# Two layers of attention and experts on 8 cores: one gate and up product for layer 1's shared expert, three-pass down projections in the two middle expert stretches

### Which function is being tuned?

```python
x = _layernorm(x + _L0_attn_ref(x, ...))
x = _layernorm(x + _L0_ffn_ref(x, ...))   # 2 shared experts, 8 routed (top 2), hidden size 256
x = _layernorm(x + _L1_attn_ref(x, ...))
x = _layernorm(x + _L1_ffn_ref(x, ...))   # 1 shared expert, 32 routed (top 8), hidden size 64

# _L1_ffn_ref, after the router has filled combine (tokens x experts):
def body(acc, expert):
    wg, wu, wd, w = expert
    h = jax.nn.silu(flat @ wg.T) * (flat @ wu.T)
    return (acc + w[:, None] * (h @ wd.T), None)
out, _ = jax.lax.scan(body, jnp.zeros_like(flat), (expert_gate, expert_up, expert_down, combine.T))
shared = jax.nn.silu(flat @ shared_gate_w.T) * (flat @ shared_up_w.T) @ shared_down_w.T
out = out + shared
```

### What does the change do?

`THREE_PASS` gets four tiles of the second stretch and seven of the third. Their high halves are made by ScalarE, the low halves of the second stretch by VectorE and those of the third by GpSimd. High halves of the two middle stretches wait for the attention scores that use the same buffers. Layer 1's shared expert has its gate and up weights in one stationary tile of 128 rows: one three-pass product instead of two, gate values in partitions 0 to 63, up values in 64 to 127. The tanh, both VectorE products and the down projection of that tile work on 64 partitions. The ring of product banks counts one place less in the stretches of layer 1. The orders of all engines are new (fewer `F` on TensorE, more `H` on ScalarE and `L` on VectorE and GpSimd, and other places for most letters).

```diff
-THREE_PASS = ((5, 7, 9, 11, 13, 15, 17, 19), (), (), (1, 3, 5, 7, 9, 11, 13, 15))
+THREE_PASS = ((5, 7, 9, 11, 13, 15, 17, 19), (7, 9, 11, 13), (3, 5, 7, 9, 11, 13, 15), (1, 3, 5, 7, 9, 11, 13, 15))
+def merged(n):
+
+    i, t = phase_of(n)
+    return PHASES[i][0] == 1 and t == 0
+
...
 POOL_ORDER = (
-    "mXmXmWWWWWAWnnnWWnWWnWFFFFFWWFFBFFFFFFXFFFXWCWWFWFFWFCCCCCWCCCCFCCFCWCCCFFCFWFFCFFFFFDFFWFDFDDDDFFDD"
-    "FDDFDDDDDDDFFFDFFFFFFNFFFFFFFFFFFFFFN"
+    "mXmXmWWWWWAWnnnWWnWWnWFFFFFWWFFBFFFFFFFFFWCWFFFFFFWWCCCFCFCCWCCCCCCFCCWCFCFFCFFFFDFFFWFFFXXDWFDDDDDD"
+    "FDFDDDDDDLDDWFLLFFDLLFFFFLLFFFFFFFNFFFFFFFFFN"
 )
...
+        def by_pool(n):
+
+            return phase_of(n)[0] == 2
...
-                        held = 2 * t + r - len(F_RINGS[i])
+                        elif merged(n):
+                            continue
+                        held = place(i, t, r) - len(F_RINGS[i])
                         if held >= 0:
-                            pe.wait_ge((s_ready, h_ready)[held % 2], FIRST_TILE[i] + held // 2 + 1)
+                            before, half = product_at(i, held)
+                            pe.wait_ge(h_ready if half or merged(before) else s_ready, before + 1)
...
-                        pe.wait_ge(hid_lo_ready, k + 1)
+                        pe.wait_ge(pool_lo_ready if by_pool(n) else hid_lo_ready, low_halves_ready(n))
...
-                    nc.tensor.matmul(F_ACC[:], ffn_dn[layer][:, down_cols(layer, t)], hid[:, n % HELD, :],
+                    k = slice(0, L1_HID if merged(n) else P)
+                    nc.tensor.matmul(F_ACC[:], ffn_dn[layer][k, down_cols(layer, t)], hid[k, n % HELD, :],
                                      start=(t == 0), stop=(n == FIRST_TILE[i + 1] - 1),
...
             def high_halves():
                 made = [n for n in range(ALL_TILES) if divided(n)]
                 for k, n in enumerate(made):
                     if k >= HELD_HI:
                         act.wait_ge(down_done, made[k - HELD_HI] + 1)
+                    if 0 < phase_of(n)[0] < len(PHASES) - 1:
+                        act.wait_ge(sc_ready, UNITS * phase_of(n)[0])
...
                 for k, n in enumerate(made):
+                    if by_pool(n):
+                        continue
                     dve.wait_ge(hid_hi_ready, k + 1)
                     nc.vector.tensor_tensor(hid_lo[:, k % HELD_HI, :], hid[:, n % HELD, :],
...
+            def low_halves():
+                made = [n for n in range(ALL_TILES) if divided(n)]
+                for k, n in enumerate(made):
+                    if by_pool(n):
+                        pool.wait_ge(hid_hi_ready, k + 1)
+                        nc.gpsimd.tensor_tensor(hid_lo[:, k % HELD_HI, :], hid[:, n % HELD, :],
+                                                hid_hi[:, k % HELD_HI, :].bitcast(F32), ALU.subtract).then_inc(pool_lo_ready, 1)
+                        yield
...
-    a["w_ffn1"], a["w_dn1"] = tiles(1, (padded(g["L1_ffn_shared_gate_w"], 0), g["L1_ffn_expert_gate"]),
-                        (padded(g["L1_ffn_shared_up_w"], 0), g["L1_ffn_expert_up"]),
+    both = np.concatenate([g["L1_ffn_shared_gate_w"], g["L1_ffn_shared_up_w"]])
+    a["w_ffn1"], a["w_dn1"] = tiles(1, (both, g["L1_ffn_expert_gate"]), (both, g["L1_ffn_expert_up"]),
                         (padded(g["L1_ffn_shared_down_w"], 1)[None], g["L1_ffn_expert_down"]))
```

More of the change, by code:

```diff
@@ L122 @@
 SP_ORDER = (
-    "WWWWWWWWWWSWRRRRRRRRWWWWWWSRRWRRWRWWRWRRSRRRRRRRRRRRRRRRRSRRRRRRRRRRRRRRRRNN"
+    "WWWWWWWWWWSWRWRRRRWWWRRRWSRRRWRRRRRWWSRRWRRRWRRRRRWRRRRRRSRRRRRRRRRRRRRRRRNN"
 )
@@ L126 @@
     "AAAAABaAAMAaAaAAxAABBBxxxxxxxxBxxxBxBbBBBBbxbyxFFFBFBxFFEFEFyFFFEEyFFFyFFyFFyyyyFyyFFFFyyFFFEEFEFFEy"
[L127 to L130, removed]
+    "FFFyFFEFEEFEyEFFEFFEEEFEEFFEFFFECFEFFFEFFCFFEFCCFFCFCCFFCFCFFCCFCCFCFcCCuCcFCCucCCcuCEcCCcuCuCcCCuuc"
+    "CCcCuECCcCFFucCEcCuFucuFcuEcuEcFuuFFuFEEEFFFFuFEuEEFFEFEEEEuFFFDFEFFFFFDEFEDFDDFFDDDDFFDDFDDFDDdFDDF"
+    "DDdDvDdvDdDDvdDdDDvDvdvDDdDvvDdDDFdvDdvDdFvdvEdEvdFvdvvFFvEEEFEFFFFvEFvEEFFEFFFFEvEFFEFEFFNFFFEFFEFF"
+    "FFEFFFEEFFFFEFEFFEEFFEEFEEEEEEENN"
 )
 ACT_ORDER = (
-    "AAAAABgaaMmXmXCmaBaBBWxWWWWnWbnxWnxWFxFnWWxnFFWbybFFFFHFHFWWFFFHFyFHyFFyHFHyXFFHFHXFWFFWCFFCFFWCWFQF"
-    "FCCQCCWFcQCcucQWuCccuQCucucQFuCcucQuccuQcucQFWuccuuFcuuFuWFFuFFuuFFuFFFDFFDWDFqqDDFDDFqdDddqvDddvqdv"
-    "DFvdvqDvdvdqvddqvddqvdvvdvdFvFvvFFvFFvvFFFFvFFFHFNFHFFHFHFHFFHFFHHNN"
+    "AAAAABgaaMmXmXCmaBaBBWxWWWWnWbnxWnxWFxFnWWxnFFWbybFFFFHFHFWWFFFHFyFHyFFyHFHyFFHFHFFWFWFCFCWFFCQFQFCC"
+    "CFCFWcQCcucQWCuccuQCucWucQFuCcucQcuuQcFcQucuccHucuFuHFuHuFFHuFXFuuFFuFFFXDFDFWFDqFWDqDDDFdqDddvqDdFd"
+    "vqDvdvdqvWDdvqdvdvqddvdqvdvdHvvdFvHvHvFFHFHvFFvvHFFFFHvFFHFFFFHFFHFFHHFHFHFHNNN"
 )
@@ L138 @@
     "AAAAAAAAqgmmaAamaAAAmBamaaamaBaBBxxrBBxBxBnxBBnBxbnbnbxbxFxFFbFbFbFFbFbFFFyFFyFFLFFFyLyFyFFFFyFFFLFF"
-    "FLFFyFyFyFFLFFLFFFLFLFCFFCFFFFFFFFCFFCFFCFFFFCFHFHCFCCuHCuFCCHuCuCCHuCuCHuCFCuCCHuCuCCHuFCCCuuHFCuFu"
-    "CFFuFFuuFFFFFFFuFuFuFFFDFFFDFFFFFDFFDDDhhFFFFDDFDFvhDDDvvhDvDDvhvDDDhvDvDDhvFDDDhvFvDvDvDhDvDvFvFFFv"
-    "vFFFFFFFvFvFvFFFFFFFFNFNFFFLFFFFFLFFFLFFFLFLFFFFLFFFFFLFFLNNNNNN"
+    "FLFFyFyFyFFLFFLFFFLFLFFCFFFCFFFFFFCFFFCFCFCFHHFFFFCCFCuHCFuCHuCCuCuCHuCCCuHCuCCHuuCCFCHFCuCuFCHuCFuu"
+    "CuLFFFLLuFuFFFFLFFFuFuFuFFFDFFFDFFFFFDFFDDFDhFhFFDDDhvFDDvFDhvDDFvDhDvFvDDvhDDvDhvDDDhvvDvDDhvDvDvvF"
+    "FFvFvFFFFFFFFvvvFFFFFFFFNFNFFLFFFFFFFFLFFFFLFFFFLFFLFFLFLFFLFFNNNNNN"
 )
 POOL_ORDER = (
-    "mXmXmWWWWWAWnnnWWnWWnWFFFFFWWFFBFFFFFFXFFFXWCWWFWFFWFCCCCCWCCCCFCCFCWCCCFFCFWFFCFFFFFDFFWFDFDDDDFFDD"
-    "FDDFDDDDDDDFFFDFFFFFFNFFFFFFFFFFFFFFN"
+    "mXmXmWWWWWAWnnnWWnWWnWFFFFFWWFFBFFFFFFFFFWCWFFFFFFWWCCCFCFCCWCCCCCCFCCWCFCFFCFFFFDFFFWFFFXXDWFDDDDDD"
+    "FDFDDDDDDLDDWFLLFFDLLFFFLLFFFFFFFNFFFFFFFFFN"
 )
@@ L303, in build @@
         hid_hi_ready, hid_lo_ready = sem("f_hidden_hi"), sem("f_hidden_lo")
+        pool_lo_ready = sem("f_hidden_lo_by_pool")
         dn_hi_done, dn_split = sem("down_hi_done"), sem("down_split")
@@ L362, in row_wait, with place, product_at @@
             return row % ROW_RING
+        def place(i, t, part):
+            return max(2 * t + part - merged(FIRST_TILE[i]), 0)
+        def product_at(i, k):
+            t, part = divmod(k + merged(FIRST_TILE[i]), 2) if k else (0, 0)
+            return FIRST_TILE[i] + t, part
         def f_bank(n, part):
             i, t = phase_of(n)
-            return F_RINGS[i][(2 * t + part) % len(F_RINGS[i])]
+            return F_RINGS[i][place(i, t, part) % len(F_RINGS[i])]
         def down_cols(layer, t):
@@ L381, in last_use, with low_halves_ready, ups_through @@
             return max(FIRST_TILE[i] + t for i in (2 * layer, 2 * layer + 1) for t in THREE_PASS[i] if t in mine)
+        def by_pool(n):
+            return phase_of(n)[0] == 2
+        def low_halves_ready(n):
+            return sum(divided(j) and by_pool(j) == by_pool(n) for j in range(n + 1))
+        def ups_through(n):
+            return sum(not merged(k) for k in range(n + 1))
         def weighted(n):
@@ L989, in gates @@
                         act.wait_ge(down_done, n - HELD + 1)
-                    nc.scalar.activation(hid[:, n % HELD, :], f_bank(n, 0)[:], ACT.Tanh, scale=0.5).then_inc(th_ready, 1)
+                    k = slice(0, L1_HID if merged(n) else P)
+                    nc.scalar.activation(hid[k, n % HELD, :], f_bank(n, 0)[k, :], ACT.Tanh, scale=0.5).then_inc(th_ready, 1)
                     yield
@@ L1379, in hidden @@
                 for n in range(ALL_TILES):
-                    h = hid[:, n % HELD, :]
+                    half = merged(n)
+                    k = slice(0, L1_HID if half else P)
+                    h, ups = hid[k, n % HELD, :], f_bank(n, 0)[L1_HID:P, :] if half else f_bank(n, 1)[:]
                     dve.wait_ge(th_ready, n + 1)
-                    nc.vector.scalar_tensor_tensor(out=h, in0=h, scalar=1.0, in1=f_bank(n, 0)[:], op0=ALU.add,
+                    nc.vector.scalar_tensor_tensor(out=h, in0=h, scalar=1.0, in1=f_bank(n, 0)[k, :], op0=ALU.add,
                                                    op1=ALU.mult).then_inc(s_ready, 1)
@@ L1385, in hidden @@
                     dve.wait_ge(s_ready, n + 1)
-                    dve.wait_ge(up_ready, n + 1)
+                    dve.wait_ge(up_ready, ups_through(n))
                     if weighted(n):
-                        nc.vector.tensor_tensor(h, f_bank(n, 1)[:], h, ALU.mult).then_inc(h_ready, 1)
+                        nc.vector.tensor_tensor(h, ups, h, ALU.mult).then_inc(h_ready, 1)
                     else:
-                        nc.vector.scalar_tensor_tensor(out=h, in0=f_bank(n, 1)[:], scalar=0.5, in1=h, op0=ALU.mult,
+                        nc.vector.scalar_tensor_tensor(out=h, in0=ups, scalar=0.5, in1=h, op0=ALU.mult,
                                                        op1=ALU.mult).then_inc(h_ready, 1)
@@ L1513, in _ @@
             in_order(POOL_ORDER, dict(
```

(2 more changed lines are left out.)

### What does the profiler show before the change?

One profiled execution on the slowest core, in us unless ns is written; L12 is line 12 of the kernel. 1 busy time (PEld: TensorE's weight loads), 2 busy tenths in 40 slices (PEclk: granted clock), 3 DMA queues, 4 the chain that ended last, 5 costly groups with the idle time before them and its releaser, 6 DMA issues.

```text
span 323.2 us, 5296 instructions; the slowest of 8 cores (321.0 to 323.2 us)
## 1 busy us (share of the span) xinstructions
PE 310.1 (96%) x1588; PEld 237.8 (74%) x1588; DVE 239.8 (74%) x690; ACT 168.1 (52%) x413; POOL 167.6 (52%) x181
## 2 busy tenths in 40 slices
PE   8889999999999999999999999999999999999991
PEld 8656885668876667788988666678899867667760
DVE  1697996969699768775664688787667458999973
ACT  3336365555265356677875342556977633343430
POOL 0034576655955462655568760422866655059831
PEclk9999999999999999999999999999999999999998
DMA  3690233392200014511103000450121000066501
GB/s 76 200 334 6 69 97 96 58 259 95 67 1 0 0 35 99 165 32 31 36 1 84 0 0 8 148 189 24 34 99 36 0 0 2 8 191 199 165 0 32
DMA packets 13151, 24.07 MB, mean 74 GB/s; under 512 B 2036, under 2 KB 3444, under 8 KB 12868
## 3 DMA queue, kind: packets, MB, share of 16 engines
q1 hardware_dynamic: 12708, 23.41, 24.6%
q10 hardware_dynamic: 416, 0.33, 0.5%
HBM read 23.05 MB, written 0.69 MB: 73 GB/s over the span
## 4 chain that ended last, share of the span: by engine, by line
PE 83%; DVE 9%; issue 2%; ACT 1%; DMA 1%; POOL 1%; DVEq 1%; POOLq 0%; ACTq 0%
PE bank L329 15%; PE bank L331 14%; PE bank L330 14%; PE bank L767 14%; PE bank L702 4%; PE bank L690 3%; PE bank L662 2%; PE bank L791 2%; PE bank L704 2%; PE bank L527 2%; PE bank L589 2%; DMA raw<-in_w_l 1%; PE bank L473 1%; DVE scratch L1220 1%; DVE row_w L1192 1%
## 5 line engine op out<-in xcount | busy, mean ns | idle before, releaser
L1489 POOL TENSOR_TENSOR hid<-hid,row_w 128x512 f32<-128x512 f32 x63 | 82.4, 1324 | 32.2 <-DVE hid L1388 18.4
L990 ACT ACTIVATE hid<-bank 128x512 f32<-128x512 f32 x74 | 44.0, 597 | 70.0 <-PE bank L331 51.0
L329 PE MATMUL bank<-x_hi,ffn_hi 128*128 128x512 f32 x148 | 70.7, 478 | 0.6 <-DVE hid L1388 0.6
L1382 DVE SCALAR_TENSOR_TENSOR hid<-hid,bank 128x512 f32<-128x512 f32 x74 | 50.4, 681 | 17.9 <-ACT hid L990 17.5
L331 PE MATMUL bank<-x_hi,ffn_lo 128*128 128x512 f32 x148 | 58.2, 393 | 0.0
L330 PE MATMUL bank<-x_lo,ffn_hi 128*128 128x512 f32 x148 | 58.0, 392 | 0.0
L767 PE MATMUL bank<-hid,ffn_dn 128*128 128x512 f32 x114 | 56.2, 593 | 0.0
L1477 POOL TENSOR_TENSOR scratch<-scratch 128x128 f32<-128x128 f32 x64 | 31.7, 520 | 35.1 <-DVE scratch L1364 35.1
L1388 DVE TENSOR_TENSOR hid<-bank,hid 128x512 f32<-128x512 f32 x64 | 44.0, 687 | 2.9 <-PE bank L331 1.5
L329 PEld LDWEIGHTS bank<-x_hi,ffn_hi 128*128 128x128 f32 x148 | 27.9, 188 | 14.8 <-issue 7.8
L330 PEld LDWEIGHTS bank<-x_lo,ffn_hi 128*128 128x128 f32 x148 | 27.9, 189 | 9.6 <-issue 6.0
(11 more groups left out here) (210 smaller groups left out, 618.7 us busy)
## 6 DMA issues: line engine op xcount, KB each, us to landing
row_w<-cw_dram SPq DMA_DIRECT2D x64, 128.0 KB, 3.0
raw<-in_w_ffn SPq DMA_DIRECT2D x18, 256.0 KB, 2.9
row_w<-cw_dram SPq DMA_DIRECT2D x16, 256.0 KB, 5.7
ffn_dn<-in_w_dn SPq DMA_DIRECT2D x1, 1280.0 KB, 10.9
raw<-in_w_l SPq DMA_DIRECT2D x3, 384.0 KB, 8.4
ffn_dn<-in_w_dn SPq DMA_DIRECT2D x1, 1088.0 KB, 14.6
late_sb<-in_late SPq DMA_DIRECT2D x1, 696.0 KB, 6.4
resid<-in_xT SPq DMA_DIRECT2D x2, 256.0 KB, 4.4
```

The costliest lines, as they stand in the source:

```text
L329: nc.tensor.matmul(out_, w_hi, m_hi, start=start, stop=False, **more)
L990: nc.scalar.activation(hid[:, n % HELD, :], f_bank(n, 0)[:], ACT.Tanh, scale=0.5).then_inc(th_ready, 1)
L1382: nc.vector.scalar_tensor_tensor(out=h, in0=h, scalar=1.0, in1=f_bank(n, 0)[:], op0=ALU.add, op1=ALU.mult).then_inc(s_ready, 1)
L1489: nc.gpsimd.tensor_tensor(h, h, row_w[:, row, :], ALU.mult).then_inc(w_ready, 1)
```

### How long did it take before?

| | before |
|---|---|
| median of 3 runs | 324.94 us |
| the profiled execution, its own time | 325.16 us |
| its span on the slowest core (core 2) | 323.2 us |
| span of the other cores | 321.0 to 322.8 us |
| busy TensorE matmul | 310.1 us (96%) |
| busy VectorE | 239.8 us (74%) |
| busy ScalarE | 168.1 us (52%) |
| busy GpSimd | 167.6 us (52%) |
| granted TensorE clock, mean of core 2 | 0.997 |

### What did the forecast say?

The prediction took TensorE as the limit from about 80 us to the end: 324.9 us less 3.3 us of its work plus 0.4 us of new waits gives 322.0 us, range 321.0 to 324.2.

### Did it help?

Faster: a run takes 0.53% less time than it did.

| | before | after |
|---|---|---|
| median | 325.03 us (4 runs, 324.61 to 325.34) | 323.21 us (5 runs, 323.02 to 323.55) |
| ratio to before | | 0.9947, interval 0.9937 to 0.9958 |
| the profiled execution, its own time | 325.16 us | 323.46 us |
| its span on the slowest core | 323.2 us (core 2) | 321.6 us (core 1) |
| mean span of the eight cores over all runs | 321.9 us (13 runs beside the experiments) | 320.4 us |

Some executions of any of these kernels are slower, with a lower granted clock on one die (here one of before, at 369.70 us), and all medians, means and ratios leave them out.

The account below looks back on a forecast made before the run.

Parts of the forecast that it names:

- TensorE is the limit where the change acts: From about 80 us to the end, TensorE's matmuls fill the windows, so work removed comes off the end nearly one for one.
- A three-pass down projection saves 0.17 us, eleven 1.9 us: On TensorE, three passes take 0.69 us against 0.86 us for a float32 down projection; eleven save 1.9 us.
- The merged product saves 2 x 0.69 us, and narrowing its down projection to 64 rows saves nothing: Layer 1's shared expert drops one three-pass product per stretch, 1.4 us; its narrower down projection keeps 512 columns, saving nothing.
- An allowance of 0.4 us for new waits, on the chain through GpSimd: Weighting, high half and low half in series before seven down projections, with two buffers, add 0.4 us of TensorE waits.
- The chain through GpSimd hides: GpSimd, idle over half of 250 to 285 us, can hold most of seven low halves, 1.3 us each, 9 us.
- The way to the other side that the prediction named: Third stretch: low halves delay GpSimd's weighting, held tiles fill; with new orders' waits, 4 us, giving 325.7 us; slower 0.07.

### Why was the prediction right in its direction and too high in its gain?

**The main cause.** The change took 3.2 us of matmul work from TensorE, and the kernel became 1.7 us faster (0.9947, 0.9937 to 0.9958). After the first 80 us TensorE's delays, the time by which its matmuls end further apart than undisturbed ones, grew by 1.5 us, from 4.8 to 6.3 us. About half of that, 0.8 us, is no wait: the shared expert's down projection on 64 rows takes 0.4 us more each time than the one on 128 rows. The other 0.7 us are waits. Two of 0.6 us are new: one for a subtraction of VectorE that ran beside a product of GpSimd and took up to 1.8 us instead of 0.7 us, and one at the end of the kernel for the last low half. The new orders took 0.5 us of waits away elsewhere. The new waits hang on VectorE: with most of layer 1's routing on VectorE left out of both kernels, the same change shortened the mean span of the cores by 2.7 us instead of 1.4 us, and the delays were 4.6 us without the change and 4.7 us with it, 0.8 us of these the 64-row projections. With the merged product alone, in the orders of before, the kernel took 324.79 us against 324.80 us: 1.4 us of products gone, 0.8 us spent again round the 64-row projections, 0.3 us in new waits, and the rest is within the interval of about 0.3 us. The 64-row extra is read from the spacing of matmuls, the same on all eight cores; a merged product with a down projection on 128 rows was not run.

**TensorE is the limit where the change acts: half right.** The prediction read it from windows at 80 to 130 and 250 to 285 us, where matmuls cover all the time. It had not looked at 190 to 215 us, where the third stretch begins: VectorE is busy there 20.3 of 25 us before and 20.8 after, with a layer norm and the routing in one fixed order with the products of the experts, and it frees a ring of three banks. A covered window also doesn't prove that nothing is delayed, as each pass is drawn 0.16 us longer than its spacing.

**A three-pass down projection saves 0.17 us, eleven 1.9 us: right.** The spacings after are 0.69 and 0.86 us again. This part carries the gain: with the third stretch's seven undone the kernel was 2.1 us slower than with them, 1.2 us of it TensorE's work and 0.7 us a longer wait behind one VectorE instruction that fell behind one of GpSimd. How much of the gain of the eleven needs the new orders was not run, as the eleven were not tried in the orders of before.

**The merged product saves 2 x 0.69 us, and narrowing its down projection to 64 rows saves nothing: the step that failed.** The two products did go, 1.4 us. But the prediction put the narrower projection at nothing, as its columns stay 512, and it cost 0.4 us in each stretch, 0.8 us in all. The merged product alone brought 0.0 us (interval about 0.3 us either way).

**An allowance of 0.4 us for new waits, on the chain through GpSimd: mis-sized, and in the wrong place.** The waits grew by 0.7 us after the first 80 us and by 0.3 us before, and none of it was on that chain.

**The chain through GpSimd hides: right.** The seven low halves took 1.28 us each, 1.3 us expected. No wait of TensorE ended with one, and the kernel without them was slower. The way to the other side that the prediction named, held tiles filling up behind GpSimd, did not happen.

**The new orders.** In the whole change they gave 0.5 us between 80 and 130 us and lost 0.7 us at the end: every run with them has 1.3 to 1.7 us of waits after 300 us, and every run with the orders of before 0.8 to 0.9 us. They suit only the new work. With the merged product alone they cost 1.6 us against the orders of before. With both parts undone under them the kernel took 329.18 us, as the extra product found six banks full and waited 2.5 us, and on seven of the eight cores TensorE's clock fell behind that pause (0.53 of full in the next 3.6 us on core 0).

### What carries over to other kernels?

Price what a merge narrows as well as what it removes: here the matmul left on 64 rows among matmuls on 128 gave back over half of the saving, and no busy share showed it. Compare the spacing of instructions with the undisturbed spacing; a busy share of 96% stood beside 6.3 us of delays here, partly invisible as idle time. Look for new waits window by window, where the second busiest engine has its dense serial pieces (routing, layer norm) and shares its time with another. And undo a part in the orders of both kernels before judging it, as a hand-set order fits one amount of work.

### What did the runs show of the hardware?

VectorE's subtractions that read two tensors in SBUF stretch when they begin while GpSimd is in a large product. The split of `x_lo` (two SBUF inputs, 128x512) took 0.69 us on core 0 before at this place and 1.44 us in the kernel after, behind the start of GpSimd's weighting:

```profile
207.53 1.44 DVE L1111 TENSOR_TENSOR x_lo<-resid,x_hi 128x512 fp32r<-128x512 f32 x1
```

```profile
207.14 1.29 POOL L1528 TENSOR_TENSOR hid<-hid,row_w 128x512 f32<-128x512 f32 x1 [0.65 <-DMA row_w<-cw_dram]
```

On core 6 of the same execution VectorE began first, and GpSimd's product is the longer one:

```profile
207.35 0.69 DVE L1111 TENSOR_TENSOR x_lo<-resid,x_hi 128x512 fp32r<-128x512 f32 x1
207.72 1.48 POOL L1528 TENSOR_TENSOR hid<-hid,row_w 128x512 f32<-128x512 f32 x1 [1.42 <-DMA row_w<-cw_dram]
```

Over all cores of the kernel after, the subtractions for `x_lo` and `hid_lo` of 128x512 from two SBUF inputs took 0.69 us on average with GpSimd's products of that size absent (48 of them) and 1.07 and 1.17 us with one alongside for over 30% of the time (51 and 113 of them); the products that read a PSUM bank and one SBUF tensor stayed at 0.69 us. The Trainium skill, GPSIMD Engine Reference, "Specifications", states that GpSimd's SBUF interfaces are shared with VectorE and that VectorE's instructions with two SBUF inputs contend for them, and the trace agrees. The late `x_lo` is the one that TensorE waited 0.65 us for at 209.12.

The float32 matmul on 64 rows among matmuls on 128 rows took 0.4 us more than one on 128 rows, with its weight load and the next one's not started ahead.

A pause of TensorE of 2.5 us was followed by the lower clock on seven cores (0.53 of full speed over 3.6 us on core 0) and by the full clock on core 4. The shorter waits of the kernel after, up to 1.0 us, left it at 1.00 in the windows shown.
